# Cross attention over 1601 keys: scores made once, kept in SBUF, lowered in place

## The chip, the cores and the metric

One core of a Trainium2 chip runs the whole kernel, a 12-sublayer decoder in one launch. The metric is the device time of one execution in microseconds. The median before is 6405.16 us (3 runs, 6396.51 to 6411.74).

## The reference

The batch is 4, with 512 query tokens of 256 features and a context of 1601 tokens of 256 features. The second sublayer, the only one that the change touches, is an 8-head cross attention with 64 features per head, in float32, followed by a residual addition and a layer norm:

```python
q = (x @ Wq).reshape(B, N, HEADS, DIM_HEAD)
k = (context @ Wk).reshape(B, M, HEADS, DIM_HEAD)
v = (context @ Wv).reshape(B, M, HEADS, DIM_HEAD)
sim = jnp.einsum('bihd,bjhd->bhij', q, k) * SCALE
attn = jax.nn.softmax(sim, axis=-1)
out = jnp.einsum('bhij,bjhd->bihd', attn, v).reshape(B, N, INNER)
return out @ Wo + bo
```

## The kernel before, in words

`l0_xattn` is one stage. It goes over 16 pairs of heads (4 batches of 4 pairs, `g`), and within a pair over 13 tiles of 128 keys (`kt`, the last with 65), so there are 208 steps. The two heads of a pair lie in partitions 0 to 63 and 64 to 127, and their products run side by side in TensorE's array.

Scores are made twice. For the maxima they are made with queries in the partitions: 16 items `scores` per pair (4 query tiles by 4 cuts of about 400 keys, both heads), reduced by VectorE straight out of PSUM (L2153). `split_maxima` negates them and splits them into three bf16 parts, TensorE turns those (`negative`, L2038), ScalarE copies the result to `below` (L2095). For the exponentials they are made again with keys in the partitions (`shifted`, L2051), and a bf16 product of ones with `below` (L2053) subtracts the maxima in the same PSUM group, so that ScalarE can exponentiate two banks of 512 columns in one instruction into a ring of three buffers (L2091). GpSimd adds the ring up into `sums` (L1970, L1973), and TensorE multiplies the ring by the values into bank 6 or 7 (`values`, L2063). At the end of a pair TensorE sums over partitions (`sums`, L2023), VectorE takes the reciprocal of 512 columns (L2158) and multiplies (L2166). Work for coming pairs is interleaved: transposes of x and of the context (`turn`, L1989, L1996), keys (L2004), queries (L2007), values (L2013), the output projection (L2029), the norm (`finish`, L2098 on ScalarE).

The order is written out: `pair_plan` makes one list, and every engine walks it and takes its own entries in that order, each engine being first in, first out. Items go through two slots of two PSUM banks and are all taken out by VectorE; banks 4 and 5 hold the shifted scores. GpSimd only adds sums and the residual. SyncE and ScalarE's queue load the context and the weights at the start.

Of the kernel before, what the change touches and what calls it, by code (L numbers as in the profile page):

```python
# [10 lines left out]
BF16 = mybir.dt.bfloat16  # L11
I32 = mybir.dt.int32
ALU = mybir.AluOpType
# [1833 lines left out]
def pair_plan(pairs, kts):  # L1847


    PAIRS = pairs  # L1850
    G = B * PAIRS
    plan = []
    keys = lambda g: [("key", g, 0), ("key", g, 1), ("query", g, 0)]
    turn = lambda b: [("turn", b, i) for i in range(5)]
    values = lambda b: [("value", b, i) for i in range(7)]
    out = lambda b: [("out", b, 0), ("out", b, 1)]
    scores = lambda g: [("scores", g, i) for i in range(TT * 4)]
    plan += turn(0) + keys(0) + scores(0)[:4] + values(0)[:3] + scores(0)[4:] + values(0)[3:] + [("negative", 0, 0)] + keys(1)
    for g in range(G):
        b, p = divmod(g, PAIRS)  # L1860
        side = scores(g + 1) if g + 1 < G else []
        if g >= 1:
            side.insert(3, ("sums", g - 1, 0))
        later = []
        if g + 2 < G:
            later += keys(g + 2)
        if p == 1 and b + 1 < B:
            later += turn(b + 1)
        if p == 2 and b + 1 < B:
            later += values(b + 1)[:4]  # L1870
        if p == 3 and b + 1 < B:
            later += values(b + 1)[4:]
        if p == 0 and b >= 1:
            later += out(b - 1)
        if g + 1 < G:
            later.insert(2, ("negative", g + 1, 0))
        if p == 0 and b >= 1:
            later.append(("finish", b - 1, 0))
        side += later
        done = 0  # L1880
        for kt in range(kts + 1):
            if kt < kts:
                plan.append(("shifted", g, kt))
            upto = len(side) * (kt + 1) // (kts + 1)
            plan += side[done:upto]
            done = upto
            if kt >= 1:
                plan.append(("values", g, kt - 1))
    plan += [("sums", G - 1, 0)] + out(B - 1) + [("finish", B - 1, 0)]
    return plan  # L1890


ITEMS = ("turn", "key", "query", "value", "scores", "sums", "out")


def l0_xattn(core, w, ctx_in):
    nc = core.nc
# [4 lines left out]
    CUT, CUTS = 401, 4  # L1902
    cuts = [(c * CUT, min(CUT, M - c * CUT)) for c in range(CUTS)]
    RING, SLOTS = 3, 3
    LAST = kt_rows(M, KT - 1)
    plan = pair_plan(PAIRS, KT)
    items = Counted()
    for what, g, i in plan:
        if what in ITEMS:
            items.add(what, g, i)  # L1910
    at = items.at
    clear_used(nc)
    with ExitStack() as ctx:
# [4 lines left out]
        kT, qT = sb("kT", [P, SLOTS, M]), sb("qT", [P, SLOTS, S])  # L1918
        v, oT = sb("v", [P, 2, KT, INNER]), sb("oT", [P, PAIRS, S])
        ring, sums, recip = sb("ring", [P, RING, 2, S]), sb("sums", [P, 2, 2, S]), sb("recip", [P, S])  # L1920
        maxima, largest, rest = sb("maxima", [P, 2, TT, CUTS, 2]), sb("largest", [P, 2, TT, 2]), sb("rest", [P, TT, 2])
        parts, below = sb("max_parts", [P, 2, TT, P], BF16), sb("below", [P, 2, S], BF16)
        ones16 = sb("ones16", [P, P], BF16)
        total = sb("total", [P, TT, D])
        names = ("filled_by_pool", "filled_by_dve", "weights_loaded", "context_loaded", "item_ready", "item_taken", "largest_ready",
                 "rest_ready", "parts_ready", "negative_turned", "negative_copied", "shifted_ready", "exp_ready", "values_added", "summed",
                 "recip_ready", "normalised", "biased", "added", "stats_ready", "moments_ready", "root_ready", "rstd_ready", "normed")
        with stage(nc, *names) as (block, *sems):
            (filled_by_pool, filled_by_dve, weights_loaded, context_loaded, item_ready, item_taken, largest_ready,
             rest_ready, parts_ready, negative_turned, negative_copied, shifted_ready, exp_ready, values_added, summed,  # L1930
             recip_ready, normalised, biased, added, stats_ready, moments_ready, root_ready, rstd_ready, normed) = sems
            slot = lambda n: core.psum[:, (n % 2) * 2 * BANK:(n % 2 + 1) * 2 * BANK].rearrange("p (j n) -> p j n", j=2)
# [3 lines left out]

            @block.sync
            def _(sp):
                full = M // P
                for b in range(B):  # L1940
                    if b >= 1:

                        sp.wait_ge(item_ready, at["turn", b - 1, 4])
                    sp.dma_start(rows[:, 0:full], ctx_in[b, 0:full * P].rearrange("(t p) d -> p t d", p=P)).then_inc(context_loaded, 16)
                    sp.dma_start(rows[0:LAST, full], ctx_in[b, full * P:M]).then_inc(context_loaded, 16)

            @block.gpsimd
            def _(pool):
                pool.memset(parts[:], 0.0).then_inc(filled_by_pool, 1)

# [9 lines left out]
                for b in range(B):  # L1960
                    for g in range(PAIRS * b, PAIRS * (b + 1)):
                        if g % PAIRS == 2:
                            residual(b)
                        for kt in range(KT):
                            e, r = step_of(g, kt), rows_of(kt)
                            pool.wait_ge(exp_ready, e + 1)
                            if kt == 0:
                                if g >= 2:
                                    pool.wait_ge(item_ready, at["sums", g - 2, 0])
                                pool.tensor_copy(sums[:, g % 2], ring[:, e % RING]).then_inc(summed, 1)  # L1970
                            else:
                                pool.wait_ge(summed, e)
                                pool.tensor_tensor(sums[0:r, g % 2], sums[0:r, g % 2], ring[0:r, e % RING], ALU.add).then_inc(summed, 1)  # L1973

            @block.tensor
            def _(pe):
                t_ = nc.tensor

                def item(what, g, i):
                    n = at[what, g, i]  # L1980
                    b, p = divmod(g, PAIRS)
                    bank = slot(n)
                    if n >= 3:

                        pe.wait_ge(item_taken, n - 2)
                    if what == "turn" and i == 0:
                        for f in range(DT):
                            for t in range(TT):
                                last = t_.transpose(bank[:, f, t * P:(t + 1) * P], core.x_all[:, g, t, f * P:(f + 1) * P], core.ident[:])  # L1989
                    elif what == "turn":  # L1990
                        if i == 1:
                            pe.wait_ge(context_loaded, 32 * (g + 1))
# [4 lines left out]
                    elif what == "key":  # L1997
                        if g == 0 and i == 0:
                            pe.wait_ge(weights_loaded, 16 * 5)
# [2222 lines left out]
```

## Time and profile before

| | us |
|---|---|
| median of 3 runs | 6405.16 |
| profiled execution, its own time | 6408.89 |
| its span | 6407.2 |
| this stage within the span (from its first DMA issue to that of the next stage) | 694.6 to 1692.0 |

The profile is one execution on the core. Durations are of single instructions; TensorE's matmuls overlap one another, so what one of them costs is read from the difference between the starts of two neighbouring groups, not from its own duration. A float32 product appears as two matmul instructions with a weight load each. "Idle before" names the releaser that ended a wait.

### The profile page before, as it was taken

Reading aid. Unit: us, or ns where it says so; the run is one execution under the profiler, and the core shown is the slowest. Engines: PE = TensorE matmul, PEld = TensorE weight load, DVE = VectorE, ACT = ScalarE, POOL = GpSimd, SP = SyncE. Lnnn points to the kernel's source line nnn. Section 1 sums busy time; section 2 is a strip of 40 time slices with the busy share of each in tenths; the row PEclk is TensorE's granted clock in tenths of the full one; section 3 lists DMA queues with packets and bytes.
Section 4 is the critical chain, followed back from the end, with each engine's and each line's share of the span. In section 5 each row is a group of like instructions: output and inputs, shape, how many; then the busy total and the mean of one; then the engine's idle time right before and its main releaser. Section 6 shows DMA issues by size and latency. Waiting matters only on the chain. (4 is left out here: it accounts for less than half of the span.)

```text
span 6407.2 us, 88542 instructions
## 1 busy us (share of the span) xinstructions
PE 4999.6 (78%) x28920; PEld 2687.3 (42%) x28975; DVE 4003.5 (62%) x13674; ACT 3175.6 (50%) x4742; POOL 2594.7 (40%) x1354
## 2 busy tenths in 40 slices
PE   5888899999578667677677666669966758888887
PEld 3444533333234344444444444446643433333325
DVE  4565444444445599999999999822354456666651
ACT  2422022222134499899899888812212313555561
POOL 1001155545420488888889887720022021000000
PEclk8999999999779687777677677679977868999998
DMA  4400100000052211101001100030004413222200
GB/s 86 72 1 0 35 11 11 1 1 1 4 86 36 65 31 28 36 25 33 27 25 28 32 14 14 9 90 1 1 14 81 67 35 76 42 52 42 42 11 27
DMA packets 175866, 206.78 MB, mean 32 GB/s; under 512 B 49380, under 2 KB 156652, under 8 KB 172012
## 3 DMA queue, kind: packets, MB, share of 16 engines
q1 hardware_dynamic: 136548, 139.15, 9.5%
q10 hardware_dynamic: 38856, 61.95, 5.7%
q8 instruction: 231, 3.78, 0.3%
q14 instruction: 231, 1.89, 0.1%
HBM read 144.68 MB, written 55.49 MB: 31 GB/s over the span
## 5 line engine op out<-in xcount | busy, mean ns | idle before, releaser
L1283 DVE MAX8 l_candidates<-psum 128x8 f32<-128x95 f32 (+1 forms) x4352 | 897.4, 253 | 131.6 <-PE psum L1097 130.8
L1110 PE MATMUL psum<-ident,l_probs 128*128 128x128 f32 (+1 forms) x3328 | 660.5, 356 | 363.9 <-ACT l_probsT L1200 338.1
L1013 POOL TENSOR_TENSOR l_below<-l_exps,l_signs 128x1601 f32<-128x1601 f32 x256 | 801.2, 3130 | 302.9 <-ACT l_signs L1216 296.8
L1020 POOL TENSOR_TENSOR l_probs<-l_exps,l_kept_signs 128x1601 f32<-128x1601 f32 x256 | 801.9, 3133 | 1.9 <-ACT l_kept_signs L1223 1.9
L1110 PEld LDWEIGHTS psum<-ident,l_probs 128*128 128x128 f32 (+1 forms) x3328 | 509.3, 184 | 552.5 <-ACT l_probsT L1200 440.7
L4035 ACT ACTIVATE l_ring<-psum 128x512 f32<-128x512 f32 (+1 forms) x832 | 460.6, 597 | 364.5 <-PE psum L3975 363.2
L4109 DVE TENSOR_REDUCE l_maxima<-psum 128x2 f32<-128x800 f32 (+1 forms) x512 | 482.3, 987 | 139.7 <-PE psum L3938 136.1
L1973 POOL TENSOR_TENSOR l_sums<-l_sums,l_ring 128x1024 f32<-128x1024 f32 x192 | 451.0, 2349 | 286.3 <-ACT l_ring L2091 284.9
L1097 PE MATMUL psum<-l_ks,l_qs 96*128 96x512 bf16 (+1 forms) x1024 | 321.1, 455 | 265.1 <-ACT l_exps L1243 264.4
L2091 ACT ACTIVATE l_ring<-psum 128x1024 f32<-128x1024 f32 (+1 forms) x208 | 213.1, 1024 | 614.9 <-PE psum L2053 614.9
L1243 ACT ACTIVATE l_exps<-psum,l_negmax 128x1601 f32<-128x1601 f32 x256 | 408.7, 1596 | 146.0 <-DVE l_negmax L1275 144.6
L1292 DVE MAX8 l_next_best<-l_below 128x8 f32<-128x1608 f32 x256 | 467.8, 1827 | 9.8 <-POOL l_below L1013 9.4
L1200 ACT ACTIVATE l_probsT<-psum 128x1024 f32<-128x1024 f32 (+1 forms) x512 | 435.1, 850 | 6.9 <-PE psum L1110 6.9
L1216 ACT ACTIVATE l_signs<-l_exps,l_edge_exp 128x1601 bf16<-128x1601 f32 x256 | 418.9, 1636 | 8.3
L1223 ACT ACTIVATE l_kept_signs<-l_exps,l_bound 128x1601 bf16<-128x1601 f32 x256 | 414.9, 1621 | 1.4 <-POOL l_probs L1020 1.4
L2723 ACT ACTIVATE l_ring<-psum 128x512 f32<-128x512 f32 (+1 forms) x480 | 262.5, 567 | 265.6 <-PE psum L2663 235.0
L2153 DVE TENSOR_REDUCE l_maxima<-psum 128x2 f32<-128x802 f32 (+1 forms) x256 | 244.7, 987 | 227.8 <-PE psum L2019 226.0
L2783 DVE TENSOR_REDUCE l_maxima<-psum 128x4 f32<-128x1024 f32 (+4 forms) x260 | 268.2, 1056 | 162.6 <-PE psum L2616 158.8
L3938 PE MATMUL psum<-l_ks,l_qs 96*128 96x400 bf16 (+1 forms) x1024 | 285.7, 363 | 56.3 <-DVE l_whole L4098 22.8
L3975 PE MATMUL psum<-l_qs,l_ks 99*128 99x512 bf16 (+1 forms) x832 | 300.9, 402 | 31.9 <-DMA l_qs<-l_below 29.4
L1312 DVE MATCH_REPLACE8 l_candidates<-l_first,l_candidates 128x34 f32<-128x34 f32 (+4 forms) x1536 | 324.9, 212 | 0.3
L1097 PEld LDWEIGHTS psum<-l_ks,l_qs 96*128 96x128 bf16 x1024 | 98.7, 117 | 457.4 <-ACT l_exps L1243 225.0
(627 smaller groups left out, 9286.2 us busy)
## 6 DMA issues: line engine op xcount, KB each, us to landing
l_ks<-l_k_parts SPq DMA_DIRECT2D x384, 50.0 KB, 2.0
l_ks<-l_k_parts SPq DMA_DIRECT2D x96, 200.1 KB, 7.0
l_ks<-l_k_parts ACTq DMA_DIRECT2D x54, 256.0 KB, 8.6
l_ctx_rows<-ctx_dram SPq DMA_DIRECT2D x8, 1536.0 KB
l_k_parts<-l_parts SPq DMA_DIRECT2D x90, 128.0 KB
l_qs<-l_q_parts ACTq DMA_DIRECT2D x36, 256.0 KB, 14.3
l_v_kept<-l_v SPq DMA_DIRECT2D x4, 1872.0 KB, 6.3
l_k_parts<-l_parts SPq DMA_DIRECT2D x24, 300.0 KB, 3.1
```

The costliest lines, as they stand in the source:

```text
L1013: pool.tensor_tensor(best.below[:, 0:M], best.exps[:, n % EXPS], bufs.signs[:], ALU.mult).then_inc(below_ready, 1)
L1020: pool.tensor_tensor(best.probs[:, n % 2], best.exps[:, n % EXPS], bufs.kept_signs[:], ALU.mult).then_inc(probs_ready, 1)
L1097: last = t_.matmul(core.psum[:, chunk(c)], best.qs[0:ROWS, g % 2, q * P:(q + 1) * P], best.ks[0:ROWS, g % 2, chunk(c)], start=True, stop=True)
L1110: last = t_.transpose(core.psum[0:r, 4 * BANK + j * P:4 * BANK + (j + 1) * P], best.probs[:, n % 2, (kt + j) * P:(kt + j) * P + r], core.i ...
L1200: nc.scalar.activation(best.probsT[:, n % SLOTS, kt:kt + count], core.psum[:, 4 * BANK:4 * BANK + count * P].rearrange("p (k n) -> p k n", ...
L1216: nc.scalar.activation(bufs.signs[:], best.exps[:, n % EXPS], ACT.Sign, scale=-1.0 - 2.0 ** -20, bias=bufs.edge_exp[:, n % 2:n % 2 + 1], a ...
L1223: nc.scalar.activation(bufs.kept_signs[:], best.exps[:, n % EXPS], ACT.Sign, bias=bufs.bound[:, n % 2:n % 2 + 1], accum_out=best.wrong[:, ...
L1283: vec.max(bufs.candidates[:, n % 2, i * BEST:(i + 1) * BEST], core.psum[:, c:c + w]).then_inc(segment_step, 1)
L1292: vec.max(bufs.next_best[:], best.below[:]).then_inc(below_taken, 1)
L1973: pool.tensor_tensor(sums[0:r, g % 2], sums[0:r, g % 2], ring[0:r, e % RING], ALU.add).then_inc(summed, 1)
L4035: nc.scalar.activation(ring[0:r, e % RING], core.bank(4 + e % 3)[0:r], ACT.Exp, scale=SCALE).then_inc(exp_ready, 1)
L4109: last = vec.reduce_max(maxima[:, g % 2, q, h, half], bank[:, :, 0:widths[half]], AX.X)
```

## The change

A pair's scores are made once, with keys in the partitions (`met`), two banks per step in turn (banks 0, 1 and 2, 3). VectorE keeps an elementwise running maximum over key tiles in `highest`; then ScalarE copies the same two banks to `kept`, which holds 16 steps, so `met` runs 16 steps ahead of the exponentials. At the end of a pair TensorE transposes `highest` (`largest`), VectorE reduces, and `shift` spreads the negated maxima over banks 4 and 5 by products of a broadcast column with the identity. VectorE adds these to the kept tile in place (`lowered`), and ScalarE exponentiates it out of SBUF. The sum over keys is now made by products with a single column of ones (`tokens`), so VectorE's reciprocal has 8 columns, and `spread` brings it back. All of these items share one PSUM bank, 7, once shifting has begun. Turns, keys, queries and values are taken out by ScalarE (the turns of batch 0 by VectorE), keys and values are no longer buffered twice, and the value sums have one bank, 6, which ScalarE empties (`hold`). The context of a batch comes in four loads instead of two.

The diff, cut to its core:

```diff
+def kept_plan(pairs, kts, ahead):
...
+    plan += [("turn_x", 0, 0), ("turn_x", 0, 1), *turn_chunk(0, 0), ("key", 0, 0), ("query", 0, 0)]
+    for i in range(ahead - kts):
+        met(i)
+        plan += [("turn", 0, 2 + i)] if i < DT else [("key", 0, 1)]
+    for g in range(-1, G):
+        b, p = divmod(g, pairs)
+        at = [[] for _ in range(kts)]
...
         if g >= 1:
+            at[3] += [("tokens", g - 1, 0)]
+            at[4] += [("spread", g - 1, 0)]
+        if p == 0 and g >= 0:
+
+            for i in range(kts // 2, kts):
+                at[i - kts // 2] += [("value", b, i)]
+            if b >= 1:
+                at[8] += [("out", b - 1, 0)]
+                at[9] += [("out", b - 1, 1)]
+                at[11] += [("finish", b - 1, 0)]
+        if p == pairs - 1 and 0 <= g < G - pairs:
+            for i in range(kts // 2):
+                at[i + 2] += [("value", b + 1, i)]
         if g + 2 < G:
+            at[1] += [("key", g + 2, 0)]
+            at[3] += [("query", g + 2, 0)]
+            at[5] += [("key", g + 2, 1)]
+            at[9] += [("key", g + 2, 2)]
+            at[10] += [("key", g + 2, 3)]
         if p == 1 and b + 1 < B:
+            at[6] += [("turn_x", b + 1, 0)]
+            at[7] += [("turn_x", b + 1, 1)]
+            at[8] += turn_chunk(b + 1, 0)
+            at[11] += turn_chunk(b + 1, 1)
         if p == 2 and b + 1 < B:
+            at[0] += turn_chunk(b + 1, 2)
+            at[2] += turn_chunk(b + 1, 3)
         if g + 1 < G:
+            at[10] += [("largest", g + 1, 0)]
+            at[11] += [("largest", g + 1, 1)]
+        for kt in range(kts):
+            e = kts * g + kt
+            if g >= 0:
+                plan.append(("lowered", g, kt))
+            met(e + ahead)
+            if e >= 1:
+                plan.append(("values", *divmod(e - 1, kts)))
+                if e % kts == 0:
+                    plan.append(("hold", g - 1, 0))
+            plan += at[kt]
+        if g + 1 < G:
+            plan.append(("shift", g + 1, 0))
...
+    RING, AHEAD = 3, MT + 3
...
+            bank_of[name] = 7 if shifted_yet else 4 + n % 4
...
+                    elif what == "tokens":
+                        pe.wait_ge(summed, KT * (g + 1))
                         for j in range(2):
+                            for q in range(TT):
+                                last = t_.matmul(bank[:, TT * j + q:TT * j + q + 1], sums[:, g % 2, j, q * P:(q + 1) * P], core.ones[:, 0:1], start=True, stop=True)
+                    elif what == "spread":
+                        taken(pe, "tokens", g, 0)
+                        for q in range(TT):
+                            for j in range(2):
+                                last = t_.matmul(bank[head(j), q * P:(q + 1) * P], recip[:, j, q:q + 1].to_broadcast([P, dh]), core.ident[:], start=True, stop=True)
...
+                def spread_shift(g):
+                    taken(pe, "largest", g, 1)
+                    if g >= 1:
+
+                        pe.wait_ge(scores_lowered, KT * g)
...
                     for q in range(TT):
+                        for j in range(2):
+                            last = t_.matmul(shift[:, j, q * P:(q + 1) * P], largest[:, g % 2, j, q:q + 1].to_broadcast([P, P]), core.ident[:], start=True, stop=True)
+                    last.then_inc(shift_ready, 1)
+
+                def met(g, kt):
...
+                    if f >= 2:
+
+                        pe.wait_ge(scores_kept, f - 1)
                     for j in range(2):
+                        last = t_.matmul(met_in(f)[0:r, j], kT[head(j), kt * P:kt * P + r], qT[head(j), g % 2], start=True, stop=True)
+                    last.then_inc(scores_ready, 1)
...
+                    if kt == 0 and g >= 1:
+
+                        pe.wait_ge(values_held, g)
...
+                    elif what == "met":
+                        f, r = step_of(g, i), rows_of(i)
+                        act.wait_ge(scores_ready, f + 1)
+                        if i >= 1:
+
+                            act.wait_ge(maxima_taken, maxima_of(g, i))
...
+                        nc.scalar.copy(kept[0:r, f % AHEAD], met_in(f)[0:r]).then_inc(scores_kept, 1)
...
+                        nc.scalar.activation(ring[0:r, e % RING], kept[0:r, e % AHEAD], ACT.Exp, scale=SCALE).then_inc(exp_ready, 1)
...
+                        vec.tensor_tensor(highest[0:r, g % 2], met_before, met_in(f)[0:r], ALU.max).then_inc(maxima_taken, 1)
+                    elif what == "lowered":
+                        e, r = step_of(g, i), rows_of(i)
+                        if i == 0:
+                            dve.wait_ge(shift_ready, g + 1)
+                        dve.wait_ge(scores_kept, e + 1)
+                        vec.tensor_tensor(kept[0:r, e % AHEAD], kept[0:r, e % AHEAD], shift[0:r], ALU.add).then_inc(scores_lowered, 1)
```

## Rows read from the trace of the kernel before

**Rows 1.** Stretches: length, busy us (x) of PE, PEld, DVE, ACT, POOL; clock, DMA.

```profile
694.60:1692.00 997.40, 945.98 (x4024) 364.83 (x4024) 453.25 (x551) 233.20 (x236) 479.48 (x225) 0.98 0.03 9
...
1630.00:1635.00 5.00, 4.29 (x12) 1.30 (x14) 0.52 (x3) 0.59 (x1) 0.00 (x0) 0.50 0.00 2
...
1650.00:1655.00 5.00, 4.78 (x22) 1.20 (x20) 0.00 (x0) 2.13 (x3) 4.71 (x3) 1.00 0.01 2
```

**Rows 2.** Timeline of TensorE, one step: start us, length, engine, line, operation.

```profile
956.00 1.13 PE L2051 MATMUL psum<-l_qT,l_kT 64*128 64x512 f32 x4
956.97 0.38 PE L2053 MATMUL psum<-l_below,l_ones 64*128 64x512 bf16 x2
957.18 1.51 PE L2019 MATMUL psum<-l_kT,l_qT 64*128 64x398 f32 x8
958.62 1.08 PE L2063 MATMUL psum<-l_ring,l_v 128*64 128x512 f32 x4
959.63 1.13 PE L2051 MATMUL psum<-l_qT,l_kT 64*128 64x512 f32 x4
```

**Rows 3.** Timeline of TensorE: transposes, then value products.

```profile
868.07 1.97 PE L1996 MATMUL psum<-ident,l_ctx_rows 128*128 128x128 f32 x16
869.96 1.08 PE L2063 MATMUL psum<-l_ring,l_v 128*64 128x512 f32 x4
...
991.62 5.42 PE L2013 MATMUL psum<-l_wv,l_ctxT 128*128 128x512 f32 x12
996.96 1.08 PE L2063 MATMUL psum<-l_ring,l_v 65*64 65x512 f32 x4
```

**Rows 4.** Groups by line and shape: count | busy, mean ns | idle before.

```profile
L1973 POOL TENSOR_TENSOR l_sums<-l_sums,l_ring 128x1024 f32<-128x1024 f32 x176 | 413.4, 2349 | 246.9 <-ACT l_ring L2091 245.6
L2004 PE MATMUL psum<-l_ctxT,l_wk 128*128 128x401 f32 x192 | 71.8, 514 | 1.1 <-DVE l_ctxT L2138 1.1
L2029 PE MATMUL psum<-l_wo,l_oT 128*128 128x256 f32 x128 | 31.2, 401 | 5.2 <-DVE l_oT L2166 5.2
L2091 ACT ACTIVATE l_ring<-psum 128x1024 f32<-128x1024 f32 x192 | 196.7, 1025 | 571.7 <-PE psum L2053 571.7
L2095 ACT CAST l_below<-psum 128x512 bf16<-128x512 f32 x16 | 9.4, 585 | 100.0 <-PE psum L2038 100.0
L2098 ACT ACT_TABLE_LOAD x4 | 5.1, 1283 | 0.1
L2166 DVE TENSOR_TENSOR l_oT<-psum,l_recip 128x512 f32<-128x512 f32 x16 | 11.1, 691 | 0.6
L1631 DVE TENSOR_TENSOR l_xT_all<-psum,l_drive 128x1024 f32<-128x1024 f32 x16 | 19.6, 1225 | 12.7 <-PE psum L1617 11.9
L1663 ACT ACTIVATE l_xT_all<-l_xT_all 128x1024 f32<-128x1024 f32 x16 | 16.9, 1058 | 58.7 <-DVE l_xT_all L1631 58.7
L1292 DVE MAX8 l_next_best<-l_below 128x8 f32<-128x1608 f32 x256 | 467.8, 1827 | 9.8 <-POOL l_below L1013 9.4
```

**Rows 5.** Timeline of TensorE in a later stage that has small float32 products.

```profile
5534.69 0.95 PE L3950 MATMUL psum<-l_sum_rows,l_held 128*128 128x4 f32 x8
5535.51 0.38 PE L3975 MATMUL psum<-l_qs,l_ks 99*128 99x512 bf16 x1
...
5538.38 1.05 PE L3956 MATMUL psum<-ident,l_wide_recip 128*128 128x128 f32 x8
5539.27 0.38 PE L3975 MATMUL psum<-l_qs,l_ks 99*128 99x512 bf16 x1
```

**Rows 6.** Timeline of TensorE around a wait, idle in brackets.

```profile
1630.71 0.61 PE L2038 MATMUL psum<-ident,l_max_parts 128*128 128x128 bf16 x4 [2.67 <-DVEq L2127]
```

**Rows 7.** Issue of the last weight load (timeline), and its landing (DMA issues, us).

```profile
697.01 0.67 ACTq L2082 DMA_DIRECT2D l_bo<-L_xattn_bo_dram  x1
...
l_bo<-L_xattn_bo_dram ACTq DMA_DIRECT2D x1, 128.0 KB, 11.2
```

**Rows 8.** Page: busy tenths of GpSimd in 40 equal slices of the span.

```profile
POOL 1001155545420488888889887720022021000000
```

More of the change, by code:

```diff
@@ L1877, in pair_plan @@
[L1877 to L1889, printed above, removed]
-    return plan
@@ L1896, in l0_xattn @@
+        if g + 1 < G:
+            plan.append(("shift", g + 1, 0))
+    plan += [("values", G - 1, kts - 1), ("hold", G - 1, 0), ("tokens", G - 1, 0), ("spread", G - 1, 0), ("out", B - 1, 0), ("out", B - 1, 1), ("finish", B - 1, 0)]
+    return plan
+TAKEN_BY_DVE = ("largest", "tokens", "spread", "out")
+KEPT_ITEMS = ("turn_x", "turn", "key", "query", "value") + TAKEN_BY_DVE
 def l0_xattn(core, w, ctx_in):
@@ L1901, in l0_xattn @@
     G = B * PAIRS
[L1902 to L1904 removed]
+    RING, AHEAD = 3, MT + 3
     LAST = kt_rows(M, KT - 1)
[L1906 to L1910, printed above, removed]
+    wide = lambda c: min(BANK, M - c * BANK)
+    chunk = lambda c: slice(c * BANK, c * BANK + wide(c))
+    plan = kept_plan(PAIRS, KT, AHEAD)
+    items, by_act, by_dve = Counted(), Counted(), Counted()
+    bank_of, before_in_bank, last_in = {}, {}, {}
+    by_engine = lambda name: "dve" if name[0] in TAKEN_BY_DVE or name[0] == "turn" and name[1] == 0 else "act"
+    shifted_yet = False
+    for name in plan:
+        if name[0] == "largest":
+            shifted_yet = True
+        if name[0] in KEPT_ITEMS:
+            n = items.add(*name)
+            (by_act if by_engine(name) == "act" else by_dve).add(*name)
+            bank_of[name] = 7 if shifted_yet else 4 + n % 4
+            before_in_bank[name] = last_in.get(bank_of[name])
+            last_in[bank_of[name]] = name
+            if not shifted_yet:
+                early_in = dict(last_in)
     at = items.at
@@ new lines, in item @@
+                        taken(pe, "turn", g, 2 * (i // 4) + 1)
+                        for k in range(DT):
+                            last = t_.matmul(bank[0:r], ctxT[:, k, i * P:i * P + r], wv[:, k], start=(k == 0), stop=(k == DT - 1))
+                    elif what == "largest":
+                        pe.wait_ge(maxima_taken, maxima_of(g, KT - 1))
+                        for q in range(TT):
+                            last = t_.transpose(bank[:, q * P:(q + 1) * P], highest[:, g % 2, i, q * P:(q + 1) * P], core.ident[:])
+                    elif what == "tokens":
@@ L2167, in take @@
-                    if what == "scores" and i == TT * CUTS - 1:
-                        split_maxima(g)
+                        last = vec.tensor_tensor(total[:, 2 * i:2 * i + 2], bank.rearrange("p (t n) -> p t n", t=2), total[:, 2 * i:2 * i + 2], ALU.add)
+                    last.then_inc(taken_by_dve, 1)
                     if what == "out":
-                        dve.wait_ge(item_taken, n)
+                        dve.wait_ge(taken_by_dve, n)
                         for t in (2 * i, 2 * i + 1):
```

338 lines of the change are left out of this document (155 added, 183 removed).

## Prediction

> **What bounds the kernel now.** The change touches one stage of the span, so I read that stage alone. First the view of stretches: in its 997.4 us TensorE is busy for 946.0, GpSimd 479, VectorE 453, ScalarE 233, at a granted clock of 0.98 [rows 1]. TensorE is the bound and runs at the 2.4 GHz level nearly throughout. Busy shares say nothing of what an instruction costs there, because matmuls overlap, so next I read the timeline of one step and took differences of starts [rows 2]: 0.97 us for the score products, 0.21 for the bf16 subtraction, 1.44 for two score items (0.72 each), 1.01 for the values, and the next step follows at once.
>
> A sum over the stage tells whether this reading is whole. Per instruction at full clock: 0.12 us for a transpose (16 in 1.89) and 0.44 for a 512-column product (12 in 5.34) [rows 3]; 71.8/192 = 0.37 for a key product of 401 columns and 31.2/128 = 0.24 for one of the output [rows 4]. Then: 208 steps x (0.97 + 0.21) = 245.4; 208 values x 1.01 = 210.1; 256 score items x 0.72 = 184.3; 256 key instructions x 0.37 = 94.7; 64 for queries x 0.44 = 28.2; 208 for values x 0.44 = 91.5; 136 transposes x 0.12 = 16.3; 16 sums, four instructions like a values step, 16.2; 16 turned maxima, priced like L2053, 3.4; 128 x 0.24 = 30.7. Together 920.8 of 997.4: TensorE works 92% of the stage, and 76.6 us are waits, most at its two ends.
>
> **The change on TensorE.** It removes the score items (184.3), the subtraction (43.7), the sums (16.2) and the turned maxima (3.4). The price of 0.97 for `met` is that of L2051, the same product. It adds, per pair:
> - `largest`: 8 transposes x 0.12 = 0.96, in all 15.4.
> - `shift`: 8 products = 16 instructions of 128 columns. The nearest row is L3956, 8 in 0.89, 0.11 each [rows 5]: 28.2 in all. That row's weights are dense and here they are a broadcast column, which no row shows; a gain is excluded, since as many columns pass. From above I take twice the price, 28 more.
> - `tokens`: 16 instructions with 128 weight columns and one moving column, like L3950, 8 in 0.82, 0.10 each: 25.6.
> - `spread`: 16 instructions at no more than 0.11: 28.2.
>
> Keys become 192 full instructions x 0.44 and 64 short ones at 0.11, 91.5, or 3.2 less. TensorE's work falls from 920.8 to 767.5, by 153.3 us: 48 us a pair instead of 57.5.
>
> **Do the others become the bound?** Per pair VectorE has 12 maxima and 13 lowerings of 1024 columns with one operand in PSUM, like L1631 at 1.225 [rows 4]; with two reductions and a product of 512 columns (0.69) that is 32.7 us. ScalarE has 13 copies (1.03, as L2091) and 13 exponentials, now out of SBUF, between 1.03 and the 1.06 of L1663; I take 1.06. With 5 items of 0.59 (L2095's length), 3.25 values and 2.5 turns it has 33.5 us. GpSimd's 13 additions are unchanged: 30.5. All lie well under 48, so TensorE stays the bound and what was moved to ScalarE costs nothing by itself. Its cover is TensorE's 3.7 us per step.
>
> **The waits that come in.** Before, the two slots let VectorE empty one while TensorE filled the other. Now `met` waits for the copy of two steps ago, that copy for the maximum, the maximum for VectorE's lowering: 1.13 + 1.23 + 1.03 = 3.4 us, against two steps of at least 1.98. It fits as long as VectorE is not behind. Following the written order through one batch, with those durations, I find TensorE waiting at these places:
> - Two items in one step share bank 7; the second waits for the first's evacuation and about 0.15 of latency. Behind `tokens` 0.3, behind the short key chunk 0.4, behind a key or value product 0.75, behind `spread` 0.9. In pairs 0 and 3 of a batch, where value products are added, that happens in steps 1, 3, 4 and 5. 8.4 us per batch.
> - The change of pairs. `shift` waits for the last lowering (0.5), queued behind VectorE's reductions. Then ScalarE has the exponential, a copy that waits for its maximum, and only then `hold`; the first values product waits for `hold`, 1.2 us, in pair 2 with a turn queued as well 2.3, in pair 0 nothing as a value product lies between. 6.7 us per batch. Together 15.1 x 3.9 batches = 58.
> - Two turns in one step, where ScalarE's copy of scores is ahead of the first evacuation: 1.6, 2.4 and 1.5 us in three of the steps, x 3 batches = 16.
> - `finish`: VectorE waits for the root, ScalarE behind its copy first loads a table (1.283, L2098), and the last `largest`, the lowering and `shift` are queued behind VectorE's norm. 4.5 us, and 0.9 behind `out`, x 3 = 16.
> - After a wait of 2.67 us TensorE stood at clock 0.50, the 1.2 GHz level, in the stretch shown [rows 1, 6]. The 4.5 us of `finish` should do the same: I add 5 us x 3 = 15.
>
> **The two ends.** The keys need all weights, and the last lands 11.2 us after its issue at 697.0 [rows 7]: at 708.2, or 13.6 us of which 2 are turns, leaving 11.6. The prologue's single waits and the slow clock at its start: 10. In the last pair there is no `met`, and GpSimd sets the pace: 13 x 2.42 (2.35 of L1973 and a gap) = 31.5 [rows 4] beside TensorE's 16.5, with 1 more for its start, 16. The tail (last sum, `tokens`, `spread`, output, norm) is a chain as before, some 21 us, of which 10 are not TensorE's work.
>
> **The sum.** 767.5 + 58 + 16 + 16 + 15 + 11.6 + 10 + 16 + 10 = 920 us. Against 997.4 that is 77 less. The profiled execution took 6408.9; it would be 6332. The median of the runs is 3.7 lower, so I predict 6405.2 - 77 = 6328 us. Half of TensorE's gain is given back as waits.
>
> **Rivals.**
> 1. *The waits hide.* If evacuations are quicker than I queued them, perhaps a third of the 105 us of inner waits is left. For it: VectorE and ScalarE are both under 70% of a pair. Against: bank 7 and the in-order queues are facts of the plan. 6328 - 70 = 6258.
> 2. *The waits are longer.* A late lowering makes the next exponential and copy late, and with only two `met` buffers nothing is stored up. With 65% more, 6328 + 68 = 6396, no change. For it: VectorE's turn-around in bare steps (2 x 1.225 = 2.45) is longer than TensorE's (1.98), and such steps stand beside each change of pairs.
> 3. *The clock falls, and the kernel is slower.* Waits of 0.5 to 2.5 us stand at each change of pairs and at the paired items. If they bring the clock down as the 2.67 us did, TensorE's products take up to twice as long over the stretch behind. Place: after every `shift`. At a stage mean clock c the 767.5 us become about 767.5/c: at 0.91 the gain is gone, at 0.86 the stage has 125 more and the run takes 6453. Against: from 1650 to 1655, in the last pair, TensorE waits for GpSimd in every step (busy 4.78 of 5.00 us), and the clock is 1.00 [rows 1]. It decides from a stage mean of 0.91 down.
>    The Trainium skill, on its page "TensorE: Matmul & The Clock Gate", section "A second HAM failure mode: psum-queue depth-cycling", says that brief idling between groups of matmuls that cycle through PSUM banks makes the clock go back and forth. By that rule this rival would hold; the trace disagrees so far, with clock 1.00 in that stretch of short waits.
> 4. *VectorE and GpSimd take turns at SBUF*, so that their 33 and 31 us add up to 64 a pair: 16 x 6.5 more than before, 6405 + 104 = 6509. Against: L1292 reads SBUF in a later stage whose slices (15 to 26) have GpSimd 80 to 90% busy [rows 8], and takes 1827 ns for 1608 elements, the same 0.96 elements per ns and small constant as PSUM reads (1225 for 1024) [rows 4].
> 5. *It does not do what it says*, as if products were made as often as before. The diff has one product per head and tile; I give it nothing.
>
> **How the numbers follow.** Chances: forecast 0.56, rival 1 0.18, rival 2 0.13, rival 3 0.09, rival 4 0.04. The measurement can tell 0.2%, 13 us, from no change. Faster: the forecast, rival 1 and half of rival 2, with a little of the others, 0.82. Within 0.2%: 0.06. Slower: 0.12. The range reaches from rival 1 with a little more, 6240, over the doubled price of `shift` and rival 2, to 6410.
>
> **What would show it.** In the new profile: start-to-start 1.98 us for `met` plus values in bare steps; 53 to 55 us from one `shift` to the next; VectorE's two kinds of tensor_tensor at 1.22 us; `shift` at 1.8 us for 16 instructions; a wait of 1 us on `hold` before the first values product in pairs 1 and 3, some 4.5 us before the `shift` after `finish`; a clock of 0.5 behind those three alone; the stage at 920 us. It is wrong if VectorE or ScalarE is busy for over 90% of a pair, if `met` waits in bare steps for its copy, if the stage's clock is under 0.95, or if the broadcast weights cost more than 0.15 us an instruction.

## The result, and the profile after

| | before | after |
|---|---|---|
| median of 7 runs each, us | 6411.02 (6396.51 to 6429.46) | 6376.55 (6368.08 to 6385.78) |
| span of the profiled execution | 6407.2 | 6374.6 |
| first product of the stage to the end of its last | 990.5 | 956.2 |

The ratio is 0.9947, with a 95% interval of 0.9932 to 0.9963: faster by 34 us, where 77 were forecast. The sign and the range held; the size was off by more than half.

The view of stretches gives what answers to [rows 1]: the stage from its first DMA issue to that of the next, the same from its first product to the end of its last (the form used for every kernel below), a change of pairs with ten steps behind it, and three short stretches.

```profile
697.40:1659.50 962.10, 854.27 (x3352) 334.74 (x3352) 522.43 (x540) 523.00 (x608) 480.64 (x224) 0.94 0.03 10
697.53:1653.77 956.24, 854.26 (x3352) 334.71 (x3352) 519.04 (x529) 522.79 (x607) 480.64 (x224) 0.94 0.03 10
1160.00:1215.00 55.00, 51.34 (x200) 18.90 (x200) 29.33 (x29) 30.90 (x38) 28.42 (x13) 1.00 0.00 1
1110.00:1116.00 6.00, 6.00 (x14) 2.04 (x14) 2.35 (x2) 2.56 (x3) 2.36 (x1) 0.50 0.00 0
1065.10:1068.60 3.50, 3.49 (x6) 1.19 (x6) 1.04 (x1) 0.00 (x0) 0.67 (x1) 0.54 0.00 0
1048.20:1051.60 3.40, 3.36 (x16) 3.28 (x16) 1.03 (x1) 2.00 (x2) 2.33 (x1) 0.56 0.00 0
```

The stage was cut from 997.4 to 962.1 us, which is all of the 34 within the noise. Its mean clock is 0.94 instead of 0.98: it is 1.00 in the stretch of 55 us, and 0.50 to 0.56, the 1.2 GHz level or close to it, in the short stretches.

The same bounds in the kernel before:

```profile
695.63:1686.11 990.48, 945.98 (x4024) 364.83 (x4024) 449.42 (x537) 233.00 (x235) 478.52 (x224) 0.98 0.03 10
```

The groups by line, of TensorE, VectorE, ScalarE and GpSimd, answer to [rows 4]:

```profile
L2119 PE MATMUL psum<-l_qT,l_kT 64*128 64x512 f32 (+1 forms) x832 | 241.0, 656 | 1.1 <-ACT l_qT L2169 0.8
...
L2274 DVE TENSOR_TENSOR l_kept<-l_kept,psum 128x1024 f32<-128x1024 f32 (+1 forms) x208 | 251.0, 1211 | 25.1 <-PE psum L2107 25.1
...
L2191 ACT COPY l_kept<-psum 128x1024 f32<-128x1024 f32 (+1 forms) x208 | 210.6, 1013 | 108.1 <-DVE l_highest L2268 93.0 <-PE psum L2119 3.3 <-ACT l_ring L2199 0.4
...
L2199 ACT ACTIVATE l_ring<-l_kept 128x1024 f32<-128x1024 f32 (+1 forms) x208 | 220.6, 1061 | 129.9 <-DVE l_kept L2274 115.5 <-POOL l_sums L2034 6.5 <-PE psum L2134 5.6
...
L2034 POOL TENSOR_TENSOR l_sums<-l_sums,l_ring 128x1024 f32<-128x1024 f32 x192 | 453.3, 2361 | 371.6 <-ACT l_ring L2199 366.1
```

Each new operation outside TensorE has the price forecast for it (1.21, 1.01 and 1.06 us), GpSimd's addition takes 2361 ns as before, and no engine but TensorE is busy for over 55% of the stage. Now the timeline of TensorE at a change of pairs, which answers to [rows 2, 3]:

```profile
1156.60 1.13 PE L2119 MATMUL psum<-l_qT,l_kT 64*128 64x512 f32 x4
1157.66 1.08 PE L2134 MATMUL psum<-l_ring,l_v 65*64 65x512 f32 x4
1158.67 1.13 PE L2119 MATMUL psum<-l_qT,l_kT 64*128 64x512 f32 x4
1160.78 1.08 PE L2134 MATMUL psum<-l_ring,l_v 128*64 128x512 f32 x4 [0.98 <-ACT l_oT L2205]
1161.79 1.98 PE L2061 MATMUL psum<-l_ctxT,l_wk 128*128 128x512 f32 x4
1163.70 1.13 PE L2119 MATMUL psum<-l_qT,l_kT 64*128 64x512 f32 x4
```

In these lines `64*128` behind the tile names is the shape of the weights: contracted rows by weight columns. Differences of starts: `met` 1.06 us where I had taken 0.97, values 1.01 as taken, and a key chunk of four instructions 1.91 where I had taken 4 x 0.44 = 1.76. The wait on `hold` is there, 0.98 us. And around a `finish`, with the `tokens` item that follows (answers to [rows 5, 6]):

```profile
1048.24 3.44 PE L2107 MATMUL psum<-ident,l_largest 128*128 128x128 f32 x16 [4.37 <-DVE l_kept L2274]
1051.62 1.13 PE L2119 MATMUL psum<-l_qT,l_kT 64*128 64x512 f32 x4
...
1062.86 1.95 PE L2082 MATMUL psum<-ones,l_sums 128*128 128x1 f32 x16
1065.11 3.55 PE L2066 MATMUL psum<-xT,l_wq 128*128 128x512 f32 x4 [0.30 <-DVE l_recip L2228]
1068.59 1.13 PE L2119 MATMUL psum<-l_qT,l_kT 64*128 64x512 f32 x4
```

The wait of 4.37 us is the forecast 4.5, and the `shift` behind it runs slowly, 3.4 us. What I had not forecast stands at 1065.11: behind `tokens`, with only 0.30 us of wait, the query item takes 3.55 us at clock 0.54. Behind two turns in one step it is the same, here behind a wait of 1.86 us:

```profile
1109.79 1.12 PE L2054 MATMUL psum<-ident,l_ctx_rows 128*128 128x128 f32 x4 [1.86 <-ACT l_ctxT L2162]
1110.84 2.08 PE L2119 MATMUL psum<-l_qT,l_kT 64*128 64x512 f32 x4
1112.84 1.97 PE L2134 MATMUL psum<-l_ring,l_v 128*64 128x512 f32 x4
```

The view of TensorE's waits in the stage (who waits for whom: us in total, times, longest):

```profile
PE psum L2054 <- ACT l_ctxT L2162: 19.3, 12, 2.0
PE psum L2107 <- DVE l_kept L2274: 13.3, 4, 4.4
PE psum L2134 <- ACT l_oT L2205: 9.8, 9, 2.0
PE psum L2134 <- ACT l_ring L2199: 9.5, 10, 1.7
PE psum L2061 <- ACT l_v L2175: 7.4, 11, 0.7
PE psum L2061 <- DMA l_bo<-L_xattn_bo_dram: 6.0, 1, 6.0
```

**Where the gain went.** I added up the differences of starts in TensorE's timeline over the stage, less the waits, per line. The bounds are those of the first product and the end of the last. A group counts as slow where it took over 0.25 us more than the median of its kind; that excess is listed apart.

| us | before | after | change | forecast |
|---|---|---|---|---|
| work, without the slow part | 937 | 815 | -122 | -153 |
| slow part | 10 | 41 | +31 | +15 |
| waits | 43 | 100 | +57 | +61 |
| stage | 990 | 956 | -34 | -77 |

Of the 43 us missing, 31 are prices of TensorE's products and 16 the clock; the waits give 4 back. That their change came out near its forecast is luck, as is shown further below: the waits before and after were each forecast too high, by about as much.

### The profile page after: what moved, and what is told of

Its sections match the earlier page's. It is cut to its first block and busy times, and to the rows that moved or that the text cites. A ratio compares the mean times of both kernels' runs of the same rounds, so it can differ in the third digit from the quotient of the medians.

```text
span 6374.6 us, 88433 instructions
## 1 busy us (share of the span) xinstructions
PE 4908.2 (77%) x28248; PEld 2654.6 (42%) x28303; DVE 4070.8 (64%) x13663; ACT 3465.3 (54%) x5114; POOL 2595.9 (41%) x1353
## 3 DMA queue, kind: packets, MB, share of 16 engines
q14 instruction: 238, 1.95, 0.1%
## 5 line engine op out<-in xcount | busy, mean ns | idle before, releaser
L2034 POOL TENSOR_TENSOR l_sums<-l_sums,l_ring 128x1024 f32<-128x1024 f32 x192 | 453.3, 2361 | 371.6 <-ACT l_ring L2199 366.1
L2268 DVE TENSOR_TENSOR l_highest<-l_highest,psum 128x1024 f32<-128x1024 f32 (+1 forms) x176 | 214.3, 1218 | 228.2 <-PE psum L2119 228.2
L4061 PE MATMUL psum<-l_qs,l_ks 99*128 99x512 bf16 (+1 forms) x832 | 302.5, 404 | 31.9 <-DMA l_qs<-l_below 29.3
L2199 ACT ACTIVATE l_ring<-l_kept 128x1024 f32<-128x1024 f32 (+1 forms) x208 | 220.6, 1061 | 129.9 <-DVE l_kept L2274 115.5
```

## The experiments

Stages are given from the first product to the end of the last: 990.5 us before, 956.2 after. A comparison stands with the median of its own runs of the kernel before (6409.6 to 6417.5). "Work" is TensorE's time from start to start less its waits, up to the last output group, slow parts included: 938.0 before, 852.1 after. The first four expectations count the stage from its first DMA issue, 962 us, so they are compared by the difference. The edits are shown shortened.

### The single-column products and the clock

```
- matmul(bank[:, TT*j+q : TT*j+q+1], sums[...], ones[:, 0:1])
+ matmul(bank[:, 64*(TT*j+q) : 64*(TT*j+q)+64], sums[...], ones[:, 0:64])
```

> The changed kernel with one edit: the sixteen float32 products of a pair's tokens item have 64 moving columns of ones instead of one (the result is the same, 64 times over). Theory: in the changed kernel the single-column products, 1.95 us a pair with next to nothing moving, bring the clock down, and that is why the query or first value item behind them took 3.55 to 3.65 us in seven of sixteen pairs and 2.99 in two. With 64 columns the item itself stays within 1.6 to 2.2 us, the items behind it take 1.9 to 2.0 us at a granted clock of 1.0 in all sixteen, and the stage goes from 962 to 945 to 952 us; the whole is 10 to 17 us shorter than the changed kernel, a ratio to the kernel before of 0.992 to 0.993. Rival: it is the wait of 0.3 us ahead and the sixteen weight loads, not the missing columns, that bring it down: the same items stay at 3.0 to 3.6 us and the stage is 962 us or longer, by up to 16 x 0.3.

(VectorE's reciprocal then reads one of every 64 columns.) Measured: stage 944.2 us, -12.0, inside the theory's 10 to 17; 6352.95 us, ratio 0.9913 (0.9890 to 0.9936). The same place in its timeline, and the `shift` behind `finish`:

```profile
1040.17 3.75 PE L2107 MATMUL psum<-ident,l_largest 128*128 128x128 f32 x16 [4.37 <-DVE l_kept L2274]
...
1055.54 2.00 PE L2082 MATMUL psum<-ones,l_sums 128*128 128x64 f32 x16
1057.84 1.98 PE L2066 MATMUL psum<-xT,l_wq 128*128 128x512 f32 x4 [0.30 <-DVE l_recip L2228]
1059.76 0.70 PE L2119 MATMUL psum<-l_qT,l_kT 64*128 64x512 f32 x2
```

With the same wait and the same sixteen weight loads the next item takes 1.98 us at all thirteen places where one follows `tokens`; in the changed kernel nine of the thirteen were slow. The rival fell: it is the single columns. The other kernels bear this out: of the same thirteen places, 4 to 8 are slow in the five further kernels that keep single columns (in one of them three stand behind a wait of 3 us), and none is in the two further ones with 64 (the four edits, with and without two met side by side). Which places are slow differs from kernel to kernel, so the single columns are needed for it at these places, and something else, which was not found, decides at which. 64 columns cost 2.00 us against 1.95, so they are nearly free. A long wait needs no single columns: the `shift` behind 4.37 us of wait is as slow here, 3.7 us, with none ahead of it.

### Finish out of the way of the shift

```
-    at[11] += [("finish", b - 1, 0)]        # pair 0
+    at[2] += [("finish", b - 1, 0)]         # pair 1
```

> The changed kernel with one edit: the layer norm's finish of a batch element stands not in step 11 of the next element's first pair but in step 2 of its second, so it is no longer ahead of the shift in VectorE's order. Theory: the shift's wait for VectorE (4.37 us three times) and the low clock of the sixteen small products behind it (3.4 us instead of 2.0) go, 3 x 5.8 = 17 us, of which up to 3 us come back where the finish now stands, beside a step that has room; stage 962 to between 945 and 950 us. Rival: the wait moves with the finish, since VectorE is as full in that step: stage 955 to 962 us.

Measured: stage 946.1, -10.1; 6355.46 us, ratio 0.9911 (0.9884 to 0.9938). A row of its waits, and one of its timeline:

```profile
PE psum L2067 <- DVE l_recip L2229: 10.2, 7, 3.0
```

```profile
1058.73 3.78 PE L2067 MATMUL psum<-xT,l_wq 128*128 128x512 f32 x4 [2.99 <-DVE l_recip L2229]
```

The 13.3 us ahead of `shift` are gone, but 3 x 2.99 stand ahead of the query item instead: its bank waits for VectorE's reciprocal, which is queued behind `finish`. The gain lies between the theory's (12 to 17) and the rival's (0 to 7), and the mechanism is half the rival's. The item behind that wait took 3.78 us; the single columns of `tokens` stand ahead of this wait too, so this place does not tell the two apart. In the kernel with the four edits below, where no single columns are left, the values behind the waits of 2.3 us (two) and 2.9 us (one) that `finish` causes took 1.9, 1.9 and 1.5 us instead of 1.01.

### Context items one to a step

```
-    at[8] += turn_chunk(b+1, 0); at[11] += turn_chunk(b+1, 1)      # pair 1
-    at[0] += turn_chunk(b+1, 2); at[2] += turn_chunk(b+1, 3)       # pair 2
+    steps 2, 8, 12 of pair 1 and 0, 2, 6, 7, 8 of pair 2: one each
```

> The changed kernel with one edit: of the next batch element's eight context items (four transposes each), none shares a step with another; they go one each into steps 2, 8 and 12 of the second pair and 0, 2, 6, 7 and 8 of the third. Theory: TensorE's waits of 1.3 to 2.0 us for ScalarE's evictions of two of them in one step (about 19 us in the stage), and the half clock of one met and one values pair behind the longest of them, go: 15 to 25 us, stage 937 to 947 us. Rival: ScalarE has 2.1 us of work in each step already, and each context item of its own costs its 1.0 us there wherever it stands: the waits are split up and keep their sum, stage 955 to 965 us.

Measured: stage 920.0, -36.2, more than either theory gave; 6324.61 us, ratio 0.9863 (0.9839 to 0.9887). Work fell by 14.9, waits by 21.4: the 19.3 us for ScalarE's evictions of these items went but for less than 1 us, and the slow part fell from 41 to 28 us. It was a queue and no lack of ScalarE's time, for its busy time is nearly unchanged (522.8 and 520.4 us). Of the choices tried this was the costliest.

### Hold ahead of the copy

```
+    at kt == 0: values(g-1, last); hold(g-1)
     met(e + ahead)
-    values(g-1, last); hold(g-1)
```

> The changed kernel with one edit: at a change of pair the last values of the old pair and the eviction of their sums (hold) stand ahead of the new pair's second met and its copy, instead of behind them. Theory: the values of the new pair wait about 1 us less for ScalarE's eviction in each of the 15 changes (9.8 us in the trace of the changed kernel), and the met, which waits for its bank in place of that, loses up to 0.3 us: stage 962 to between 950 and 956 us. Rival: the eviction of the sums ahead of the copy delays the copy, VectorE's maximum and with them the next step by as much as it gains: stage 960 to 965 us.

Measured: stage 937.5, -18.7, more than the theory's 6 to 12; 6349.39 us, ratio 0.9907 (0.9884 to 0.9930). Waits fell by 6.9 (that on `hold` from 9.8 to 2.0), work by 11.8, of which 10 are slow parts that went. The gain is over twice the wait that was removed. Of the slow parts that went, 4 us are at the query items behind `tokens` (six of the thirteen places are slow instead of nine), the rest is spread over `met`, keys and the output. Why a wait of 1 us that is gone does that is not shown.

### An extra change of item in the kernel before

```
-            plan += side[done:upto]
+            late = 1 if kt >= 1 and upto - done >= 2 and all(s[0] == "scores" for s in side[done:upto]) else 0
+            plan += side[done:upto - late]
...
                 plan.append(("values", g, kt - 1))
+            plan += side[upto - late:upto]
```

> The kernel before with one edit and the same instructions: in each step with two or more score items, one of them stands behind the step's values instead of ahead of them, so TensorE goes once more from a half-height score product to another kind and back. Theory (a TensorE step costs more when the kind of product or the destination changes than the long groups of the prices suggest, about 0.1 to 0.2 us per change): TensorE's work in the stage goes from 938 to 950 to 975 us with no new waits. Rival (a product costs what its columns cost, wherever it stands): work stays within 3 us of 938, and the stage within 3 us, unless waits grow.

Measured: stage 985.4, -5.1; ratio 0.9992 (0.9983 to 1.0002), no change; work 936.7, against 938.0. The theory as I put it fell: a change of item or of destination costs nothing. The timeline shows what does:

```profile
956.18 0.94 PE L2021 MATMUL psum<-l_kT,l_qT 64*128 64x401 f32 x4
956.96 1.02 PE L2053 MATMUL psum<-l_qT,l_kT 64*128 64x512 f32 x4
957.82 0.38 PE L2055 MATMUL psum<-l_below,l_ones 64*128 64x512 bf16 x2
958.03 0.84 PE L2021 MATMUL psum<-l_kT,l_qT 64*128 64x401 f32 x4
958.80 1.08 PE L2065 MATMUL psum<-l_ring,l_v 128*64 128x512 f32 x4
959.82 0.94 PE L2021 MATMUL psum<-l_kT,l_qT 64*128 64x401 f32 x4
```

The score products of L2053 take 0.86 us behind a score item, both with 64 contracted rows, and 0.96 behind values, with 128 [rows 2]. The moved score item pays instead: two groups of four take 0.77 and 0.78, where eight in a row took 1.44. In either order a step has two changes of the weights' shape, from the values' 128 by 64 to the 64 by 128 of the three other kinds, and back.

### Met issued twice

```
+    for _ in range(2):
         for j in range(2):
             last = t_.matmul(met_in(f)[0:r, j], kT[...], qT[...], ...)
```

> The changed kernel with each met's two products issued twice, one after the other into the same bank: 416 more products of 512 columns in the stage, no change of kind between them. Theory (within a group a product costs 0.43 us, and 0.1 to 0.2 us more is paid once where the kind changes; and TensorE is the path nearly everywhere): a met costs 0.86 us more, 208 x 0.86 = 179 us, less the part of the 100 us of waits that the extra work fills (30 to 50): stage 956 to between 1085 and 1105 us. Rival (each pair of half-height products costs 0.97 to 1.06 us wherever it stands): work up by 202 to 220 us. Rival for the path (ScalarE or VectorE set the pace in the plain steps): stage up by less than 100 us.

Measured: stage 1103.3, +147.0, inside the theory's range; 6511.75 us, ratio 1.0166 (1.0146 to 1.0187).

```profile
903.40 1.99 PE L2120 MATMUL psum<-l_qT,l_kT 64*128 64x512 f32 x8
905.32 1.08 PE L2135 MATMUL psum<-l_ring,l_v 65*64 65x512 f32 x4
```

Eight in 1.92 us against four in 1.06: the second pair costs 0.86, x 208 = 179 us. 147 of them are in the stage, with 15 us less of waits and 14 less of slow parts. TensorE is the path nearly everywhere, and `met` has 0.20 us in each step that is no product's own time.

### Two met side by side

```
+    late = g >= 0 and kt in (0, 2, 4, 6, 8, 11)
     met(e + ahead)   # if not late
     values(...); plan += at[kt]
+    met(e + ahead)   # if late
```

> The changed kernel with one edit: in six of a pair's thirteen steps (0, 2, 4, 6, 8 and 11) met stands behind the step's values and items instead of ahead of them, so that two met stand next to each other and so do two values. Theory (a product costs about 0.1 us more where the number of contracted rows goes from 128 to 64 or back, as met behind score items took 0.86 and behind values 0.96, and its pair of half-height products 0.86 when issued twice in a row): per two steps two of four such changes go, TensorE's work falls by 0.2 us x 6 x 16 = 19 us and the stage from 956 to 937, with up to 5 us more gained at the change of pair, where hold is ahead of the met. Rival (the price belongs to the item that starts a new bank, whatever stands beside it, as an extra item boundary in the kernel before left its work unchanged): work within 3 us, and two met in a row then wait for the copies of two steps ago: stage 960 or more.

Measured: work 832.1, -20.0 where the theory said -19; but the stage is 973.9, +17.7; 6386.80 us, ratio 0.9954 (0.9940 to 0.9969). Its waits:

```profile
PE psum L2138 <- ACT l_ring L2203: 32.1, 24, 1.7
PE psum L2111 <- DVE l_kept L2278: 21.7, 14, 5.0
PE psum L2058 <- ACT l_ctxT L2166: 15.4, 12, 1.9
```

The price of a change is real, 0.2 us for two changes saved, and work fell by what that gives. (One confounded part: in step 0 this also puts `hold` ahead of `met`.) Evacuations that come in pairs cost more than it gives: waits went from 100 to 138 us.

But the rule as the expectation puts it, by the number of contracted rows, is too narrow. This timeline has a key chunk between two values groups, and that of the changed kernel has values ahead of `spread`:

```profile
1064.67 1.08 PE L2138 MATMUL psum<-l_ring,l_v 128*64 128x512 f32 x4
1065.68 1.98 PE L2065 MATMUL psum<-l_ctxT,l_wk 128*128 128x512 f32 x4
1067.59 1.08 PE L2138 MATMUL psum<-l_ring,l_v 128*64 128x512 f32 x4
```

```profile
1579.44 1.08 PE L2134 MATMUL psum<-l_ring,l_v 128*64 128x512 f32 x4
1580.35 1.04 PE L2088 MATMUL psum<-ident,l_recip 128*64 128x128 f32 x16
```

Keys and values both contract 128 rows, yet the chunk takes 1.91 us from start to start, as at all 17 such places and as it does ahead of `met`. Values take 1.01 us ahead of a key chunk and of `met` alike, and 0.91 at all 15 places ahead of `spread`, whose weights have the values' own shape. So the price goes with a change of the shape of the weights, in rows or in columns. By what mechanism is not shown.

### The sums as before

```
- 8 products with sums as weights, one column of ones moving; reciprocal of 8 columns; spread
+ 2 products with ones as weights, 512 columns of sums moving; reciprocal of 512 columns
```

> The changed kernel with one part of the change undone: the sums of the exponentials over keys as in the kernel before, with ones as the weights and the 512 queries moving (two products instead of sixteen), a 512-column reciprocal and no spread item. Theory (the sixteen single-column products cost 1.95 us with 0.3 us of wait ahead, bring the clock down behind them, and the spread item costs 1.07 and its wait): TensorE's work falls by 16 x (1.95 - 1.0) + 17 + 11 = 43 us, and VectorE's reciprocal of about 3.4 us returns part of it as waits of the items whose eviction it holds up, 16 x 0.5 to 1.5; stage 956 to between 920 and 940 us. Rival: the reciprocal stands ahead of VectorE's maxima and lowerings, which TensorE's next steps wait for, and takes back all of it: stage 950 to 975 us.

Measured: stage 988.1, +31.9, beyond either; 6410.54 us, ratio 1.0007 (0.9997 to 1.0018). Rows of its waits, and one of its groups:

```profile
PE psum L2066 <- DVE l_sums L2227: 24.2, 7, 3.5
PE psum L2071 <- DVE l_sums L2227: 20.8, 6, 3.5
```

```profile
L2227 DVE RECIPROCAL l_sums<-psum 128x512 f32<-128x512 f32 x15 | 50.4, 3357 | 11.8 <-PE psum L2081 11.8
```

The reciprocal of 512 columns takes 3.36 us, and the next item needs the bank that it reads: 3.5 us of wait at 13 of 16 places, 45 us. TensorE's work fell by 14 us only, for behind these waits products ran slowly, in a stage with a mean clock of 0.92 (the query items took 49.0 us instead of 40.0). With the sums done the old way all of the change's gain is gone; `tokens` and `spread`, 50 us of TensorE's work, pay for themselves. (GpSimd waits for one more operation of VectorE's in this version, which was not taken apart.)

### Four edits together

The first four edits, with `finish` in step 5 of the second pair.

> The changed kernel with four edits together: 64 moving columns in the tokens item, the context items one to a step, values and hold ahead of met at a change of pair, and the layer norm's finish in step 5 of the second pair (apart from the others it stood in step 2, where the wait moved with it to the reciprocal, 10 us in the stage). Theory (the four act in different places and add): the single edits took 12, 36, 19 and 10 us off the stage of 956 us, finish in step 5 takes 13 to 17: stage 956 - (12 + 36 + 19 + 15) = 874, and up to 15 us less gain where two of them remove the same slow stretch: 874 to 890 us, the whole 6285 to 6320 us, a ratio to the kernel before of 0.980 to 0.985. Rival (what single edits gained came from the clock's phase in other stretches and does not add): stage 905 to 920 us.

Measured: stage 895.2, -61; 6304.84 us, ratio 0.9838 (0.9819 to 0.9858).

Its row of the stretches, and the longest of its waits:

```profile
695.22:1590.44 895.22, 825.76 (x3352) 323.66 (x3352) 519.52 (x529) 520.43 (x607) 480.94 (x224) 0.97 0.03 11
```

```profile
PE psum L2137 <- ACT l_ring L2202: 18.0, 14, 2.9
```

Between the two expectations. The gains of the single edits (12.0, 36.2, 18.7, 10.1) sum to 77; 61 came. The clock is back at 0.97 and the slow part down to 15 us, so what two edits each removed of it counts once: the waits that the single edits removed sum to 34.6 us and 33.4 went, the slow parts sum to 39 and 25 went. `finish` still costs up to 2.9 us, now as a wait for the exponentials, because ScalarE loads two tables, 1.28 us each, around the root. The last run has in addition two met side by side.

> The four edits' kernel (64 columns for the tokens, one context item to a step, values and hold ahead of the met in step 0, finish in step 5 of the second pair; stage 895 us) with met behind values and items in steps 2, 4, 6, 8 and 11 too. Theory: another 0.2 us x 5 x 16 = 16 us off the stage, 879 us, the whole about 6290 us. Rival: VectorE and ScalarE get their scores in bursts of two and TensorE waits for their copies: stage 890 to 905 us.

Measured: stage 927.1, +31.9 against the four edits, beyond the theory and the rival; 6346.35 us, ratio 0.9897 (0.9881 to 0.9912). Work fell by 16.6, the forecast 16, and the wait for the exponentials rose from 18.0 to 37.9 us. The four edits alone are the best version that was found, 61 us faster than the changed kernel by the stage and some 70 by the ratios ((0.9947 - 0.9838) x 6410).

## Why the prediction was right and wrong

The step that failed is the price list of TensorE's work: it was to fall by 153 us and fell by 122, because products were priced from runs and neighbours that the new order does not have. The second is the clock's term, 15 us where 31 came.

**The bound: right.** TensorE was taken as the path, with ScalarE's copies hidden. `met_twice` shows it: 147 of 179 added us reach the stage.

**"The price of 0.97 for `met` is that of L2051, the same product": wrong.** It is the same product with other neighbours. In the kernel before, the score products had values, of another weight shape, ahead of them, and the score item behind them paid for the way back: four of its instructions by themselves took 0.77, eight 1.44, so 0.67 without and 0.77 with it. With the items gone `met` pays at both ends: 1.06, clean 220 us in all instead of 199. The experiment with two met side by side bears this out with its 20 us.

**"192 full instructions x 0.44": wrong for items that stand alone.** 0.44 was read in runs of twelve in 5.34 us [rows 3]. After the change four stand between values and `met`, both of other shapes, and cost 1.91, 0.15 more; the short key chunk costs 0.66 and not 0.44. Clean, keys went up by 12 us where I had 3 less, value items by 9 where I had none. The removed items were under-priced also: scores and subtraction were 248 us in the clean sum, not 228. Everything priced on TensorE, in us (without slow parts):

| | forecast change | measured |
|---|---|---|
| scores, subtraction, old sums and maxima removed | -248 | -269 |
| `met` against L2051 | 0 | +21 |
| keys, queries, value items, turns | -3 | +26 |
| `largest`, `shift`, `tokens` | +69 | +81 |
| `spread` | +28 | +16 |
| values, output | 0 | +2 |
| sum | -153 | -122 |

(The rows add to within 1 us of the sums.) The forecast's sum for before had hidden this: it came to 920.8 us of work and called 76.6 waits, where the timeline has 947 and 43 (50 in the bounds of the forecast). A sum that leaves 76 us unlisted is no proof of its prices; the waits should have been added up by themselves.

**The waits: mostly right in place, their sum by luck.** +57 against +61. But the forecast has 58 + 16 + 16 + 11.6 + 10 + 16 + 10 = 138 us of waits after the change, and 106 came (100 between the first and the last product, 6 outside), just as the 76.6 before were 50. Most of what did not come is in the first term, the items of one bank and the changes of pairs: 34 us instead of 58. The turns took 21 instead of 16, `finish` with `out` 15.5 as against 16, and the two ends 36 instead of 48. Place by place: `finish` 4.37 three times (4.5 forecast), `hold` 0.98 (1.2 in the list of waits, 1 among the signs), behind `tokens` 0.30 (0.3), turns 1.3, 1.97, 1.86 (1.6, 2.4, 1.5). At the start the keys waited 6.0 us for the last weight load. From one `shift` to the next it was 51 to 72 us, 58.9 on average over a batch, where 53 to 55 were named as a sign; `met` plus values took 2.07 us and not 1.98.

**"The 4.5 us of `finish` should do the same: I add 15": right there, too narrow.** `shift` behind it took 3.4 us instead of 1.95 in all three places. But `met` and values also ran at half clock behind the turns' waits of 1.86 and 1.97 us (2.00 us for 1.06 in `met`), and nine of thirteen items behind `tokens` by its single columns. The slow part was 41 us. Rival 3 had the mechanism, and happened in part: a mean of 0.94, under the 0.95 that the prediction had named as speaking against it, and over the 0.91 from which it would decide. Over the stretch from 1160 to 1215, with waits of up to 1 us, the clock stayed at 1.00.

The Trainium skill, page "TensorE: Matmul & The Clock Gate", section "A second HAM failure mode: psum-queue depth-cycling", lets brief idling between groups that cycle through PSUM banks move the clock back and forth. The trace agrees for the waits of about 2 us (clock 0.50 from 1110 to 1116) and not for those of a pair without turns (1.00).

**The other rivals.** VectorE and GpSimd do not take turns: 1.21 and 2.36 us beside each other. Rival 1 (the waits hide) happened in a small part: of the 90 us of inner waits without the clock 71 came, where the rival left a third. Rival 2 (they are longer) did not. Against rival 4 the prediction names slices 15 to 26 as 80 to 90% busy; the last two show 7 [rows 8], which changes nothing in it.

## What to carry to other kernels

Price a TensorE product by the neighbours it will have: 0.86, 0.96 or 1.06 us for the same four instructions here, by on how many sides the shape of the weights changes. When a wait on TensorE can be moved away, the stage may gain more than the wait, for slow products behind it can go with it (waits fell by 21.4 us with the turns apart and the stage by 36.2; by 6.9 and 18.7 with `hold` first); such gains do not add up from edit to edit as those of the waits do. And two items of one bank in the same step are worth spreading first: the whole change gave 34 us, the placing of its eight context items another 36.

## What was not expected of the hardware

- Eight products, sixteen instructions, of one moving column (1.95 us) are followed by slow products at 9 of 13 places; with 64 columns (2.00 us) at none.
- Four float32 instructions with weights of 64 by 128 cost 0.86 us among their like, and 0.10 more on each side where the weights' shape changes. Values (128 by 64) cost 0.91 ahead of their like and 1.01 ahead of any other; a chunk of four with weights of 128 by 128 costs 1.91 between other shapes, and 1.76 as part of a longer run. The change of shape counts with 128 contracted rows on both sides too.
- `spread`, 16 instructions with 64 weight columns and 128 moving, takes 0.98 us; `shift`, with 128 weight columns and as many moving, 1.95. The first writes its products to the two halves of the partitions in turn, the second to all. Why one is half the other was not tried.
